# Keys' chain by chunks, the first turned input blocks in banks of their own, the bias on GpSimd, the first unit by halves, the maximum in two steps

**Profile.** How to read it: one execution, slowest core, us unless ns; L and a number is a source line. 1 busy time by engine, 2 the same in 40 slices (tenths; PEclk the granted TensorE clock), 3 DMA queues, 4 the chain that set the end, 5 groups by cost and what they waited for, 6 DMA issues and landing times.

```text
span 256.9 us, 4630 instructions
## 1 busy us (share of the span) xinstructions
PE 237.8 (93%) x1702; PEld 150.9 (59%) x1707; DVE 181.8 (71%) x342; ACT 159.2 (62%) x263; POOL 75.2 (29%) x115
## 2 busy tenths in 40 slices
PE   5899999878987979989999999999999999999994
PEld 2586776634433456453564375267468778878883
DVE  0779899889997888989699998986932612324035
ACT  1256545597216978977986797798673666352420
POOL 4434788561003023200903900920540100000000
PEclk9999999999999999999999999999999999999999
DMA  6999692000000000000000000000000000200204
GB/s 209 351 384 220 170 281 98 0 3 0 4 0 0 0 0 3 0 3 0 4 0 0 3 0 4 0 3 0 0 3 1 0 0 0 84 0 4 81 0 163
DMA packets 11872, 13.32 MB, mean 52 GB/s; under 512 B 2788, under 2 KB 10852, under 8 KB 11620
## 3 DMA queue, kind: packets, MB, share of 16 engines
q1 hardware_dynamic: 11852, 13.05, 16.8%
HBM read 10.95 MB, written 2.10 MB: 51 GB/s over the span
## 4 chain that ended last, share of the span: by engine, by line
PE 54%; DVE 18%; issue 3%; POOL 2%; ACT 2%; DVEq 0%; POOLq 0%
PE ps L890 18%; DVE big L1630 6%; PE ps L975 5%; DVE big L1706 5%; PE ps L765 4%; PE ps L798 4%; PE ps L829 4%; PE ps L742 4%; PE ps L720 4%; PE ps L810 2%; DVE st L319 1%; DVE x_sb L1678 1%; PE ps L780 1%; PE ps L352 1%; PE ps L818 1%
## 5 line engine op out<-in xcount | busy, mean ns | idle before, releaser
L1706 DVE SCALAR_TENSOR_TENSOR big<-big,mask 128x1024 f32<-128x1024 f32 x40 | 49.6, 1299 | 0.0
L1200 ACT ACTIVATE big<-ps,shift_c 128x1024 f32<-128x1024 f32 x40 | 42.8, 1113 | 6.2 <-PE ps L765 5.2
L1184 ACT ACTIVATE big<-ps,b1e 128x512 fp8e4<-128x512 f32 x32 | 21.9, 686 | 27.9 <-PE ps L890 27.9
L1428 POOL TENSOR_TENSOR x_sb<-x_sb,borow 128x256 f32<-128x256 f32 x16 | 19.5, 1251 | 36.4 <-DVE big L1706 36.4
L890 PE MATMUL ps<-big_r,w1eh 128*128 128x512 f32 x96 | 26.6, 399 | 0.2 <-issue 0.2
L1820 DVE TENSOR_TENSOR big<-ps,big 128x256 f16<-128x256 f32 x16 | 6.8, 424 | 21.1 <-PE ps L975 20.3
L765 PE MATMUL ps<-r,kz 32*128 32x512 f32 x128 | 21.1, 640 | 0.0
L1630 DVE TENSOR_SCALAR_CACHE_REDUCE big<-ps,b1i 128x1024 f32<-128x1024 f32 (+1 forms) x17 | 19.6, 1221 | 0.5 <-PE ps L670 0.5
L890 PEld LDWEIGHTS ps<-big_r,w1eh 128*128 128x128 f32 x96 | 17.5, 188 | 4.2 <-issue 0.6
L332 POOL TENSOR_TENSOR nmean<-st,minus 128x4 f32<-128x4 f32 x12 | 3.4, 285 | 50.2 <-DVE st L319 50.2
L670 PE MATMUL ps<-r 128*128 128x512 bf16 x62 | 15.8, 381 | 2.5 <-DVE big L1630 2.0
(11 more groups left out here) (191 smaller groups left out, 464.4 us busy)
## 6 DMA issues: line engine op xcount, KB each, us to landing
x_sb<-x SPq DMA_DIRECT2D x4, 512.0 KB, 6.6
big<-w SPq DMA_DIRECT2D x2, 1024.0 KB, 9.8
out<-r SPq DMA_DIRECT2D x3, 512.0 KB, 2.9
big<-maskT SPq DMA_DIRECT2D x1, 1024.0 KB, 11.8
big<-w_1T SPq DMA_DIRECT2D x1, 1024.0 KB, 6.5
w1e_sb<-w_1T SPq DMA_DIRECT2D x1, 1024.0 KB, 7.8
big<-maskT SPq DMA_DIRECT2D x4, 208.0 KB
wq_sb<-wq1T SPq DMA_DIRECT2D x1, 512.0 KB
```

The source lines that it names most:

```text
L1184: nc.scalar.activation(h8[:, blk % 2, m, :], ps[:, relu_bank(m, blk), :], ACT.Relu, bias=b1e[:, m:m + 1], saturate=False).then_inc(f_h8, 1)
L1200: nc.scalar.activation(es[:, u], ps[:, 2 * (u % 2):2 * (u % 2) + 2, :], ACT.Exp, scale=HD ** -0.5, bias=shift_c[:]).then_inc(t_exp, 1)
L1428: nc.gpsimd.tensor_tensor(x_sb[:, t, :], x_sb[:, t, :], borow[:], ALU.add).then_inc(x_bo, 1)
L1706: nc.vector.scalar_tensor_tensor(out=es[:, u], in0=es[:, u], scalar=CAP, in1=mask[:, 1 if u < 2 else 0, TB * blk:TB * (blk + 1)].unsqueeze ...
```

**Starting point.**

| | us |
|---|---|
| median of three runs | 260.15 |
| the profiled execution's own time | 258.92 |
| its span | 256.9 |
| busy: TensorE matmul / VectorE / ScalarE / GpSimd | 237.8 / 181.8 / 159.2 / 75.2 |
| first unit's bias and maximum starts | 56.62 |
| last unit's ends | 76.7 |
| reduction over the three columns of maxima (L1642) | 0.18 |

**Computes.**

```python
# layer 1: alpha = softmax(Q K^T), K = key Wk^T; x = x + alpha V
alpha = softmax(einsum('bqd,bkd->bqk', Q, K)); out = einsum('bqk,bkd->bqd', alpha, V)
# layer 2
def quant_linear(x, w, b):
    xq, s_in = quant_act_uint8(x)                # s_in = max over ALL of x / 255
    wq, s_w = quant_weight_int8_perchannel(w)    # s_w = row maximum / 127
    bq = round(b / (s_in * s_w)) * (s_in * s_w)
    return einsum('btd,fd->btf', xq, wq) + bq
h = relu(quant_linear(x, w1, b1))                # 1024 hidden columns
return quant_linear(h, w2, b2)                   # needs the maximum over all of h first
```

**Change tried.** k0T is copied in two parts, and the product with wq0 takes them as they come. The turned chunks of blocks 0 and 1 get four banks: ScalarE copies chunk 0 of both, VectorE chunk 1 of both. Two of these banks belong to units 0 and 1, so their matmuls also wait for those copies. b1i is scaled and rounded by GpSimd instead of VectorE. Unit 0 is handed over and read in two halves. hm8 is now three columns wide: multiplied by s1w first, then reduced in one step.

```diff
+        def turned_input(blk, c):
+            k, at = (((0, 0), (1, 0)), ((5, 0), (3, 0)), ((0, 0), (0, 1)), ((5, 0), (5, 1)))[blk][c]
+            return ps[:, k, :].bitcast(BF16)[:, TB * at:TB * (at + 1)]
...
-            last.then_inc(p_k, 1)
+                last.then_inc(p_k, 1)
...
-            pe.wait_ge(p_ke, 1)
             pe.wait_ge(g_cent, 1)
-            for m in range(DC):
-                for k in range(DC):
+            for k in range(DC):
+                pe.wait_ge(p_ke, k + 1)
+                for m in range(DC):
                     last = mm(bank(4 + m, B * NK), wq0_sb[:, k, m * P:(m + 1) * P], k0T[:, k, :],
...
                     for h in range(2):
+                        if m == 0:
+                            pe.wait_ge(b_xqT, 2 * pair + h + 1)
                         if m == 0 and pair == 0:
-                            pe.wait_ge(b_xqTv if h else b_xqT, 1)
-                        elif m == 0:
-                            pe.wait_ge(b_xqT, 2 + h)
+                            pe.wait_ge(b_xqTv, h + 1)
+                        if m == 1 and pair == 0 and h == 0:
+                            pe.wait_ge(b_xqTv, 2)
...
-                        if u == 2 * FC - 1 and h == 0:
+                        if u in (0, 2 * FC - 1) and h == 0:
                             last.then_inc(b_mm, 1)
...
-            act.wait_ge(p_k, 1)
-            nc.scalar.copy(k0T, ps[:, 1:1 + DC, 0:B * NK]).then_inc(p_ke, 1)
+            for m in range(DC):
+                act.wait_ge(p_k, m + 1)
+                nc.scalar.copy(k0T[:, m, :], ps[:, 1 + m, 0:B * NK]).then_inc(p_ke, 1)
...
-                for h in range(1 if pair == 0 else 2):
+                for h in range(2):
                     blk = 2 * pair + h
                     act.wait_ge(b_T, blk + 1)
+                    if pair == 0:
+                        nc.scalar.copy(xqT[:, 0, TB * blk:TB * (blk + 1)], turned_input(blk, 0)).then_inc(b_xqT, 1)
...
+            pool.wait_ge(w_bias, 3)
+            nc.gpsimd.tensor_scalar(b1i[:], b1i[:], sc[:, 3:4], RN, ALU.mult, ALU.add).then_inc(w_unit, 1)
+            pool.wait_ge(w_unit, 2)
+            nc.gpsimd.tensor_scalar(b1i[:], b1i[:], -RN, None, ALU.add).then_inc(w_unit, 1)
...
-            dve.wait_ge(b_T, 2)
-            nc.vector.tensor_copy(xqT[:, :, TB:2 * TB], ps[:, 5, :].bitcast(BF16).rearrange("p (c t) -> p c t", c=DC)
-                                  ).then_inc(b_xqTv, 1)
-
-            link(nc.vector.tensor_scalar(b1i[:], b1i[:], sc[:, 3:4], RN, ALU.mult, ALU.add))
-            link(nc.vector.tensor_scalar(b1i[:], b1i[:], -RN, None, ALU.add))
+            for blk in range(2):
+                dve.wait_ge(b_T, blk + 1)
+                nc.vector.tensor_copy(xqT[:, 1, TB * blk:TB * (blk + 1)], turned_input(blk, 1)).then_inc(b_xqTv, 1)
+
+            dve.wait_ge(w_unit, 3)
...
-            for u in range(2 * FC - 1):
+            hidden_max(0, 0, 1)
+            hidden_max(0, 1, 1)
+            for u in range(1, 2 * FC - 1):
                 hidden_max(u)
...
-            link(nc.vector.tensor_reduce(hm8[:], hmx[:], AX_X, ALU.max))
-            link(nc.vector.tensor_tensor(hm8[:], hm8[:], s1w[:], ALU.mult))
-            nc.vector.tensor_reduce(sc[:, 0:1], hm8[:], AX_X, ALU.max).then_inc(s_col, 1)
+            link(nc.vector.tensor_tensor(hm8[:], hmx[:], s1w[:].unsqueeze(2).broadcast_to((P, FC, 3)), ALU.mult))
+            nc.vector.tensor_reduce(sc[:, 0:1], hm8[:].rearrange("p m h -> p (m h)"), AX_X, ALU.max).then_inc(s_col, 1)
```

More of the change, by code:

```diff
@@ L176, in layers_kernel @@
         s1w, b1i = sb("s1w", [P, FC]), sb("b1i", [P, FC])
-        hmx, hm8 = sb("hmx", [P, FC, 3]), sb("hm8", [P, FC])
+        hmx, hm8 = sb("hmx", [P, FC, 3]), sb("hm8", [P, FC, 3])
         sc2 = sb("sc2", [P, FC])
@@ L643, in input_turn @@
                 pe.wait_ge(b_xqa if blk // 2 else b_xq, blk % 2 + 1)
[L644 to L648, removed]
+                if blk > 1:
+                    pe.wait_ge(b_xqT, blk - 1)
                 for c in range(DC):
                     for j in range(TPB):
-                        last = nc.tensor.transpose(o[:, c, j * P:(j + 1) * P], xq[:, TPB * blk + j, c * P:(c + 1) * P],
-                                                   idb[:])
+                        last = nc.tensor.transpose(turned_input(blk, c)[:, j * P:(j + 1) * P],
+                                                   xq[:, TPB * blk + j, c * P:(c + 1) * P], idb[:])
                 last.then_inc(b_T, 1)
@@ L661, in first @@
                     elif u > 1:
-                        pe.wait_ge(b_h, u - 1 if u < 6 else u - 2)
+                        pe.wait_ge(b_h, u if u < 6 else u - 1)
                     for h in range(2):
+                        if m == 0:
+                            pe.wait_ge(b_xqT, 2 * pair + h + 1)
                         if m == 0 and pair == 0:
-                            pe.wait_ge(b_xqTv if h else b_xqT, 1)
-                        elif m == 0:
-                            pe.wait_ge(b_xqT, 2 + h)
+                            pe.wait_ge(b_xqTv, h + 1)
+                        if m == 1 and pair == 0 and h == 0:
+                            pe.wait_ge(b_xqTv, 2)
                         t = TB * (2 * pair + h)
@@ L691, in weight_turn @@
                 last.then_inc(w_T, 1)
-            pe.wait_ge(b_xqT, 3)
+            pe.wait_ge(b_xqT, 4)
             pe.wait_ge(w_q, 8)
@@ L704, in _ @@
             pe.wait_ge(w_ev, 3)
-            pe.wait_ge(b_h, 14)
+            pe.wait_ge(b_h, 15)
             warm(10)
@@ L1113, in _ @@
             for pair in range(NBLK // 2):
-                for h in range(1 if pair == 0 else 2):
+                for h in range(2):
                     blk = 2 * pair + h
                     act.wait_ge(b_T, blk + 1)
-                    nc.scalar.copy(xqT[:, :, TB * blk:TB * (blk + 1)],
-                                   ps[:, 5 * h, :].bitcast(BF16).rearrange("p (c t) -> p c t", c=DC)).then_inc(b_xqT, 1)
+                    if pair == 0:
+                        nc.scalar.copy(xqT[:, 0, TB * blk:TB * (blk + 1)], turned_input(blk, 0)).then_inc(b_xqT, 1)
+                    else:
+                        nc.scalar.copy(xqT[:, :, TB * blk:TB * (blk + 1)],
+                                       ps[:, 5 * h, :].bitcast(BF16).rearrange("p (c t) -> p c t", c=DC)).then_inc(b_xqT, 1)
                 if pair == 0:
@@ L1624, in hidden_max @@
                 pair, m = u // FC, u % FC
-                dve.wait_ge(b_mm, u + h + 1)
+                at = 2 if h else pair
+                dve.wait_ge(b_mm, u + h + 1 + (u > 0))
                 if u == 3:
@@ L1632, in hidden_max @@
                     ps[:, hidden_bank(u) + h:hidden_bank(u) + h + n, :].rearrange("p h t -> p (h t)"), b1i[:, m:m + 1],
-                    -1.0e38, ALU.add, ALU.max, accum_out=hmx[:, m, pair + h:pair + h + 1]).then_inc(b_h, 1)
-            for u in range(2 * FC - 1):
+                    -1.0e38, ALU.add, ALU.max, accum_out=hmx[:, m, at:at + 1]).then_inc(b_h, 1)
+            hidden_max(0, 0, 1)
+            hidden_max(0, 1, 1)
+            for u in range(1, 2 * FC - 1):
                 hidden_max(u)
@@ L1638, in _ @@
             hidden_max(2 * FC - 1, 1, 1)
-            dve.wait_ge(b_h, 2 * FC + 1)
-            dve.wait_ge(w_unit, 1)
-            link(nc.vector.tensor_reduce(hm8[:], hmx[:], AX_X, ALU.max))
-            link(nc.vector.tensor_tensor(hm8[:], hm8[:], s1w[:], ALU.mult))
-            nc.vector.tensor_reduce(sc[:, 0:1], hm8[:], AX_X, ALU.max).then_inc(s_col, 1)
+            dve.wait_ge(b_h, 2 * FC + 2)
+            link(nc.vector.tensor_tensor(hm8[:], hmx[:], s1w[:].unsqueeze(2).broadcast_to((P, FC, 3)), ALU.mult))
+            nc.vector.tensor_reduce(sc[:, 0:1], hm8[:].rearrange("p m h -> p (m h)"), AX_X, ALU.max).then_inc(s_col, 1)
             spread_max(2, 0, 4)
```

**Outcome.** The kernel needs nearly the same time, 0.36% less.

The changed kernel takes 258.42 us (median of 20 runs); before takes 259.44 us in as many runs. The medians lie 1.02 us apart; the ratio, which is taken over fast runs (one of the changed kernel's 20 was slow), is 0.9964, with a 95% interval of 0.9948 to 0.998: 0.36% faster, or 0.93 us. The profiled execution took 258.67 us, its span 256.1 us (256.9 before).

What follows compares the result with a forecast made beforehand. The prediction took VectorE's chain of 16 units at 1.21 us each, hence unit 1's start, to bound the second stretch, and b2c's load the first. It summed 0.6 + 0.2 + 0.1 to 259.2 us, between 258.3 and 260.0.

Steps and rivals of the forecast that it cites:

- The keys' gain: Start of kernel: about 0.7 us won on TensorE becomes VectorE's wait for b2c's load; 0 to 0.1 us lasts.
- That moment doesn't move: Ahead of VectorE's first weight maximum: b2c's load, issued at 11.29, still lands at 19.39.
- Unit 1's start: VectorE's chain of 16 units: unit 1 starts near 57.25 instead of 57.83, gaining 0.6 us, up to 0.95.
- only just in time: First units: with the bias steps off VectorE, TensorE barely keeps it fed; unit 1 starts near 57.25.
- The bias: Ahead of the first units: two bias steps, 1.15 us, leave VectorE; counted within unit 1's 0.6 us gain.
- The maximum: After the last unit: dropping the first of three reductions gives 0.2 us.
- The way to slower: Blocks 2 and 3 quantised about 0.5 us later delay unit 6, or GpSimd steps come late: about 261.0 us; slower 0.07.

**Why the prediction was right, and where its steps were off.**

**The outcome.** Forecast were 0.95 us less than before (259.2 us for 260.15) and "faster"; measured are 0.93 us less, a ratio of 0.9964. The main cause is the earlier start of unit 1 (the second of the 16 units in which VectorE adds the bias to the first quantised product and takes its maximum): 3.06 instead of 3.92 us after ScalarE's first copy of the turned input, 0.86 us, which VectorE's chain of units hands on unchanged to the second product (18.87 us from unit 1's start to the last unit's end, before and after). The two-step maximum adds 0.18 us, and the keys' chain nothing.

That the difference came so close is partly luck. The sum was 0.6 us for unit 1, 0.2 for the maximum and up to 0.1 for the keys; the traces show 0.86, 0.18 and, ahead of the first copy of the turned input, a loss of 0.12. Two errors of opposite sign cancel. And the time itself lies at the edge of the range of 258.3 to 260.0: timed side by side, before took 259.44 us, not the 260.15 of its first three runs, and the changed kernel 258.42.

**The keys' gain is swallowed: right, though by more than the one load.** The step said that TensorE's 0.7 us in the keys' chain would end as a wait of VectorE for the load of b2c (a bias of 1 KB, the last of four loads on one semaphore), ahead of the first maximum over the weights. The trace after shows that wait, 0.74 us, with b2c named. With the old keys' chain put back alone the kernel took 258.30 us, against 258.42 us with the whole change: no loss. But with b2c and the other bias, b1c, off that wait, 1.13 us of waiting for the weights' loads were left; the kernel took 257.97 us, and the second product started 0.2 us earlier. With w1's load alone to wait for, VectorE went straight on, and the kernel took 257.57 us. The queue of loads up to b2c, and not b2c alone, is what swallows the gain.

**"That moment doesn't move", said of b2c's landing: wrong.** It followed its issue by 8.0 to 8.2 us in every trace, and the issue lay at 11.29 to 12.14 in the traces with the old keys' chain and at 11.41 to 12.24 in those with the new one. So it moves from execution to execution, with either chain. In one execution with the old chain VectorE waited 0.66 us too. In the two traces compared, b2c was issued 0.12 us later in the changed kernel, and the weights' first maximum started 0.12 us later, where the term was 0 to 0.1 us of gain.

**Unit 1's start: the right mechanism, its size too small.** The term was 0.6 us, up to 0.95; 0.86 was measured. The copies of half a block took 0.58 us each, as estimated. The sum had the second half's matmuls of unit 0 begin 0.25 us behind ScalarE's copy, as the trace before suggested (54.92 to 55.20). They began 0.06 us behind it (55.52 to 55.58), and the six matmuls up to unit 1 were done within 1.5 us. The 0.25 us was a misreading: the row that starts at 55.20 counts seven matmuls where the kernel issues eight, and in the whole trace of before there are 62 records of these matmuls beside 64 weight loads. The first weight load started at 54.97; in the kernel before with the bias moved, whose row holds all eight, the first matmul began 0.06 us behind the copy (55.18 to 55.24). Timeline of before, then of that kernel:

```profile
54.97 0.11 PEld L670 LDWEIGHTS ps<-r 128*128 128x128 bf16 x2 [0.36 <-ACT r L1117]
```

```profile
55.24 2.06 PE L670 MATMUL ps<-r 128*128 128x512 bf16 x8 [0.19 <-ACT r L1117]
```

That TensorE now feeds VectorE only just in time was right: the second half of unit 0 started 0.72 us behind the first and unit 1 0.87 us behind the second, where the halves of the last unit follow 0.67 us apart.

**The bias: its place in the sum was right, its price was not its own work.** The step counted 1.15 us of work on the bias b1i leaving VectorE. Put back alone, the bias cost 0.42 us of the 0.86 in the trace (258.79 us, where the noise hides the size); moved alone in the kernel before, it won 0.28 us from the first copy to the second product, since VectorE then waits 0.83 us for TensorE (that kernel's time, 260.32 us beside 259.63, didn't show it; why is open). The own banks and the halves keep 0.44 us without it. The parts need each other: 0.28 and 0.44 make 0.72, not 0.86.

**The maximum: right.** 0.2 us were forecast, 0.18 us are seen between the last unit and the second product (4.60 to 4.42 us). No run changed it alone.

**The way to slower didn't come about.** It was that ScalarE, copying twice, would quantise blocks 2 and 3 late and hold up unit 6, or that the bias steps on GpSimd would come late. ScalarE did quantise them about 0.6 us later (first at 55.42 instead of 54.82), but the wait ahead of unit 6, for TensorE's product, is 0.47 us before and after. The bias steps were done on GpSimd at 52.57, 2.9 us ahead of the first unit.

**What to carry to other kernels.**

Before counting a gain early in a kernel, find the next wait for a load on the engine that bounds what follows: a start made earlier by 0.5 us became 0.74 us of waiting. Give each load that is needed on its own a semaphore of its own; taking w1's load off the one shared by four loads brought 0.85 us here, nearly as much as the whole change. Before reading a gap at the head of a row of matmuls, count them against the kernel: here one missing record looked like 0.2 us of waiting. And a chain that passes from engine to engine is shortened by all links together: freeing VectorE of the bias alone showed 0.83 us of waiting for TensorE.

**What the runs showed of the hardware.**

A tiny operation can take as long as the neighbour's. The two steps on the bias b1i handle 128x8 values and took 0.58 and 0.55 us on VectorE, while GpSimd's operations of 0.62 us on w2 ran; a like operation on 128x16 values, 4 us earlier and with GpSimd idle, took 0.23 us. The timeline of before (the GpSimd row holds two operations, which start at 55.36 and 55.94):

```profile
51.09 0.23 DVE L1588 TENSOR_SCALAR qscale<-rstd,sc 128x16 f32<-128x16 f32 x1
...
55.36 1.20 POOL L1366 TENSOR_SCALAR r<-big 128x512 bf16<-128x512 f32 x2
55.43 0.58 DVE L1619 TENSOR_SCALAR b1i<-b1i,sc 128x8 f32<-128x8 f32 x1
...
56.04 0.55 DVE L1620 TENSOR_SCALAR b1i<-b1i 128x8 f32<-128x8 f32 x1
```

The first GpSimd operation lasts to 55.98 (0.62 us), the second to 56.56; the two VectorE steps end at 56.01 and 56.59, each just behind one. With the bias put back on VectorE in the changed kernel the first step fell later into a GpSimd operation and took 0.26 us, again ending (55.61) just behind it (55.59). On GpSimd the two steps took 0.39 and 0.25 us. The Trainium skill, "SBUF — State Buffer", section "Who interferes with whom", says that VectorE and GpSimd share a pair of ports, that VectorE contends for it in the modes that use two ports, which `tensor_scalar` can enter, and that whichever issues first gets the pair for the whole instruction and fully blocks the other. The three ends agree with that; the mode that these steps ran in is in no trace. No run took GpSimd's work away, so the blocking is read from the ends and from the 0.23 us alone.

The keys' eight matmuls took 3.49 us in one execution and 4.48 us in another, at a granted clock of 1.00 in both; timelines of the changed kernel with b1c and b2c on their own semaphore, and of the kernel before with the bias moved:

```profile
4.53 3.49 PE L441 MATMUL ps<-ctx_sb,r 128*128 128x308 f32 x8
```

```profile
4.46 4.48 PE L435 MATMUL ps<-ctx_sb,r 128*128 128x308 f32 x8
```

In the shorter execution the matmuls begin 0.51 us apart from 5.20 to 6.74 and 0.26 us apart from 7.07 on; in the longer one they begin 0.51 us apart from 5.14 to the end. So the pace doubled in one and not in the other, and the granted clock of the stretch doesn't show it. The traces of the kernel before and of the changed kernel differ in this too: their eight matmuls took 3.52 and 4.36 us.

That makes the keys' gain, as VectorE sees it, vary as well: it was through with the operation ahead of the weights' maximum at 18.20 to 19.05 in the four traces with the new chain, and at 19.30 to 19.77 in the four with the old one. What makes the pace double wasn't tried.
